# ScalarE logarithm and Newton step in the token stages, 39 tiles in the second mixtures, last values one step later

**Trace summary.** The page is one execution under the profiler, slowest core; times in us unless marked ns, Lnnn a source line. Parts: engine busy times, 40 slices in busy tenths (PEclk is TensorE's granted clock), DMA queues, the critical chain, the costliest instruction groups (busy, mean ns, idle before and its releaser), DMA issues. The chain is left out here.

```text
span 1740.3 us, 35890 instructions
## 1 busy us (share of the span) xinstructions
PE 1259.4 (72%) x11158; PEld 868.5 (50%) x11158; DVE 1099.0 (63%) x4020; ACT 760.2 (44%) x1560; POOL 886.0 (51%) x1164
## 2 busy tenths in 40 slices
PE   3339967988888884996335887588788788848870
PEld 2239954555554543995224776234343434347760
DVE  6634226888888753223885644588888988444445
ACT  1113225776666752221111222478877788512220
POOL 5745554354555423554774656434546555235560
PEclk9999986999999986998556999589998999869995
DMA  9312216544000001223224765100000000036655
GB/s 294 120 62 71 71 61 153 134 109 98 16 26 13 14 14 31 73 70 100 81 61 124 205 193 162 37 13 17 17 24 23 15 12 14 19 113 195 198 170 148
DMA packets 105376, 146.65 MB, mean 84 GB/s; under 512 B 14192, under 2 KB 84336, under 8 KB 105264
## 3 DMA queue, kind: packets, MB, share of 16 engines
q1 hardware_dynamic: 85824, 107.33, 22.7%
q0 software_dynamic: 17408, 35.82, 6.0%
q10 hardware_dynamic: 2032, 2.10, 0.4%
HBM read 80.79 MB, written 64.40 MB: 83 GB/s over the span
## 5 line engine op out<-in xcount | busy, mean ns | idle before, releaser
L1341 DVE TENSOR_REDUCE a_mx<-a_psS 128x2 f32<-128x512 f32 (+1 forms) x512 | 314.5, 618 | 69.6 <-PE a_psS L1856 59.7
L1653 ACT ACTIVATE a_PT<-a_psE 128x512 f32<-128x512 f32 (+1 forms) x512 | 275.5, 551 | 96.9 <-PE a_psE L1899 92.5
L1856 PE MATMUL a_psS<-a_KT,a_QT 54*128 54x256 bf16 (+1 forms) x1024 | 181.1, 273 | 55.1 <-DVE a_mx L1341 47.0
L1899 PE MATMUL a_psE<-a_QM,a_KT 56*128 56x256 bf16 (+1 forms) x1024 | 182.4, 270 | 15.5 <-issue 9.4
L2319 PE MATMUL e_psH<-e_rowsT,e_w 128*128 128x256 f32 x640 | 164.3, 402 | 39.4 <-DVE e_rowsT L2361 24.4
L2404 POOL DMA_INDIRECT slots_y<-e_y,e_ids x160 | 156.8, 980 | 46.6 <-issue 26.0
L2352 ACT ACTIVATE e_sg<-e_psH,e_w 128x256 f32<-128x256 f32 x160 | 67.2, 471 | 227.4 <-PE e_psH L2319 169.0
L1923 PE MATMUL a_psV<-a_PT,a_vx 128*32 128x256 f32 (+1 forms) x2048 | 160.5, 386 | 0.0
L2319 PEld LDWEIGHTS e_psH<-e_rowsT,e_w 128*128 128x128 f32 x640 | 120.0, 198 | 62.0 <-DVE e_rowsT L2361 25.7
L2232 POOL DMA_INDIRECT slots_y<-e_y,e_ids x128 | 124.7, 974 | 48.4 <-POOL e_ids L2230 28.9
L2186 ACT ACTIVATE e_hT<-e_psH 128x1024 f32<-128x1024 f32 x64 | 65.6, 1024 | 174.8 <-PE e_psH L2156 174.7
(11 more groups left out here) (357 smaller groups left out, 2962.4 us busy)
## 6 DMA issues: line engine op xcount, KB each, us to landing
e_w<-in_pack SPq DMA_DIRECT2D x80, 450.0 KB
slots_x<-tail SPq DMA_DIRECT2D x8, 2193.0 KB, 12.9
e_rows<-slots_x SPq DMA_DIRECT2D x80, 129.0 KB
e_rows<-spans_x SPq DMA_DIRECT2D x64, 129.0 KB
a_got<-slots_y SPq DMA_DIRECT2D x32, 256.0 KB
t_got<-slots_y SPq DMA_DIRECT2D x32, 256.0 KB, 2.7
slots_y<-e_y,e_ids POOLq DMA_INDIRECT x288
spans_x<-tail SPq DMA_DIRECT2D x4, 1032.0 KB, 9.9
```

The source lines that it names most:

```text
L1341: nc.vector.tensor_reduce(mx[u][:, t, 4 * g + r:4 * g + r + 3:2], psS[c % 2][:, :, 0:cols], AX, ALU.max).then_inc(s_max, 1)
L1653: nc.scalar.activation(PT[:, c % 4, :, q0:SEQ], psE[c % 2][:, :, q0:SEQ], ACT.Exp).then_inc(s_e, 1)
L1856: ins = nc.tensor.matmul(psS[c % 2][:, hh, 0:cols], QT[u][64 * r:64 * r + MAXR, k, t * P:(t + 1) * P], KT[u][64 * r:64 * r + MAXR, k, 0:co ...
L1899: ins = nc.tensor.matmul(psE[c % 2][:, hh, q0:SEQ], KT[u][64 * r:64 * r + MAXR + 2, k, kt * P:(kt + 1) * P], QM[u][64 * r:64 * r + MAXR + ...
```

**Timings so far.**

| what | value |
|---|---|
| time, median of 3 runs | 1750.58 us (1746.66 to 1755.21) |
| profiled execution: its own time, its span | 1742.29 us, 1740.3 us |
| TensorE, VectorE, ScalarE, GpSimd busy | 72%, 63%, 44%, 51% of the span |
| mean granted TensorE clock | 0.874 of full speed |

**Reference program.**

```python
x = x + 0.5 * L0_ffn(layernorm(x))       # top 2 of 8 experts with a capacity, gelu, 512 wide
x = x + L0_attn(layernorm(x))            # causal, rotary, decay bias, 16 heads of 8
x = x + 0.5 * L0_ffn(layernorm(x))
x = x + 0.5 * L1_ffn(layernorm(x))       # top 2 of 8 experts without a capacity, silu(a) * g
x = x + L1_attn(layernorm(x))            # full, 16 heads, q, k, v normalised for each head
x = x + 0.5 * L1_ffn(layernorm(x))
```

**Modification.** The inverse root in the token stages becomes `exp(-0.5 * ln(v))` on ScalarE with one Newton step on VectorE. ScalarE writes the two copies of the normalised rows and copies the gates. VectorE converts the row numbers straight into the tile that the scatter reads, with one semaphore for each of four buffers. The second mixtures run 39 tiles, the largest count that 8192 rows in eight groups can need. In the second attention the last two value units of a batch move into the next step, and their copy, the divisions and one operand copy move by a unit or so.

```diff
 MOE_TILES = (TOPK * TOKENS + E * (ROWS - 1)) // ROWS
 MOE_TILES += -MOE_TILES % TILES_HELD
+MOE_FULL = (TOPK * TOKENS - E) // ROWS + E
...
+    def act_root(self, act, b, u):
+        act.wait_ge(self.s_var, b + 1)
+        self.nc.scalar.activation(self.log[:, u, :], self.vare[:, u, :], ACT.Ln).then_inc(self.s_log, 1)
+        act.wait_ge(self.s_log, b + 1)
+        self.nc.scalar.activation(self.root[:, u, :], self.log[:, u, :], ACT.Exp, scale=-0.5).then_inc(self.s_root, 1)
+    def newton_pieces(self, dve, link, b, u):
+        nc = self.nc
+        def halved():
+            dve.wait_ge(self.s_root, b + 1)
+            dve.wait_ge(self.s_less, b + 1)
+            link.later(nc.vector.scalar_tensor_tensor(out=self.half[:, u, :], in0=self.root[:, u, :], scalar=-0.5,
+                                                      in1=self.root[:, u, :], op0=ALU.mult, op1=ALU.mult))
+        def by_variance():
+            link.sync()
+            link.later(nc.vector.tensor_tensor(self.log[:, u, :], self.half[:, u, :], self.vare[:, u, :], ALU.mult))
+        def refined():
+            link.sync()
+            link.later(nc.vector.scalar_tensor_tensor(out=self.rstd[:, u, :], in0=self.log[:, u, :], scalar=1.5,
+                                                      in1=self.root[:, u, :], op0=ALU.add, op1=ALU.mult))
+        def shifted():
+            link.sync()
+            nc.vector.tensor_tensor(self.shift[:, u, :], self.less[:, u, :], self.rstd[:, u, :],
+                                    ALU.mult).then_inc(self.s_shift, 1)
+        return halved, by_variance, refined, shifted
...
-            nc.vector.tensor_copy(self.rows0[:, w, :], self.rows_f[:, u, :]).then_inc(self.s_rows, 1)
+            if self.direct:
+                nc.vector.tensor_copy(self.rows[:, w, :], self.rows_f[:, u, :]).then_inc(self.s_rows_of[w], 1)
+            else:
+                nc.vector.tensor_copy(self.rows0[:, w, :], self.rows_f[:, u, :]).then_inc(self.s_rows, 1)
...
+        if self.direct:
+            pool.sem_inc(self.s_seen, 1)
+            pool.wait_ge(self.s_rows_of[w], 1)
+            pool.sem_clear(self.s_rows_of[w])
+            return
...
-                if route and has(s):
-                    route.norm.pool_rstd(pool, s, w % 2)
...
-                    route.pool_scatter(pool, chain, s - 2, (w + 2) % 4)
-                chain.restart()
+                    route.pool_scatter(pool, chain, s - 2, (w + 2) % 4, True)
...
                 if comb and has(s):
-                    comb.dve_add(dve, link, s, u, w)
+                    dve.wait_ge(comb.s_gate, s + 1)
+                    for k in range(TOPK):
+                        for t in range(TPB):
+                            comb.dve_add_one(dve, link, s, u, w, k, t)
...
+                    newton = route.norm.newton_pieces(dve, link, s - 1, 1 - u) if has(s - 1) else ()
+                    number = route.number(dve, link, s - 2, u, (w + 2) % 4, psP[u]) if has(s - 2) else ()
+                    for n in range(5):
+                        for piece in newton[n:n + 1] + number[n:n + 1]:
+                            piece()
                     if has(s - 1):
-                        route.dve_norm(dve, s - 1, 1 - u, (w + 3) % 4)
-                    if has(s - 2):
-                        for piece in route.number(dve, link, s - 2, u, (w + 2) % 4, psP[u]):
-                            piece()
+                        route.dve_ids(dve, s - 1, (w + 3) % 4)
                 link.restart()
...
         @block.scalar
         def _(act):
-            if not route:
-                return
-
             def step(s, w):
-                route.act_T(act, s, w % 2, psT[w % 2])
-                route.norm.act_second(act, s, w)
-
-            looped_steps(act, 0, 0, BATCHES, BATCHES - 1, step, 4)
-            route.act_end(act)
+                if comb and has(s + 2):
+                    comb.act_gate(act, s + 2, w % 2)
+                if route and has(s + 1):
+                    route.norm.act_root(act, s + 1, (w + 1) % 2)
+                if route and has(s):
+                    route.norm.act_rows(act, s, w % 2, w)
+                    route.act_T(act, s, w % 2, psT[w % 2])
+            if route:
+                nc.scalar.preload_act_table_set("natural_log_exp_and_others")
+            looped_steps(act, -2, 2, 14, 15, step, 4)
...
+        LATE = 0 if causal else 1
...
                 maxima(1, 2)
                 add(0, 1)
                 maxima(2, 3)
-                if has(s - 2):
-                    divide(s - 2, 0)
                 add(1, 0)
                 maxima(3, 4)
                 if has(s + 1):
                     split_a(s + 1, v)
+                if has(s - 2):
+                    divide(s - 2, 0)
                 maxima(4, 5)
                 add(1, 1)
                 maxima(5, 6)
+                do(stats, 0)
+                maxima(6, 7)
                 if has(s - 2):
                     divide(s - 2, 1)
-                do(stats, 0)
-                maxima(6, 7)
                 if has(s + 1):
                     split_b(s + 1, v)
                 do(stats, 1)
...
                 v = 1 - u
                 if has(s - 1):
                     queries_out(s - 1, v)
-                if has(s - 2):
-                    weighted_out(s - 2, u, 1)
                 def exps(lo, hi):
                     for c in range(lo, hi):
...
                             unit_exp(s - 1, c)
                 exps(0, 1)
+                if has(s - 2):
+                    weighted_out(s - 2, u, 1)
                 if has(s - 3):
                     route.norm.act_rows(act, s - 3, v, v)
                 exps(1, 2)
...
                 exps(6, 8)
                 if has(s + 2):
                     scaled_project_out(s + 2, u, 1)
+                exps(8, 9)
                 if has(s - 2):
                     divided_out(s - 2)
-                exps(8, 9)
                 if has(s + 1):
                     copies_of_b(s + 1, v)
                 exps(9, 10)
...
                     heads_rsqrt(s + 2)
                 if has(s + 1):
                     operands_out(s + 1, v, 1)
-                exps(14, 16)
+                exps(14, 15)
                 if has(s + 1):
                     operands_out(s + 1, v, 2)
+                exps(15, 16)
             step = causal_step if causal else full_step
...
             def side_work(s, u, n):
                 v = 1 - u
-                if n == 0 and has(s - 2):
+                if n == LATE and has(s - 2):
                     back(s - 2, u, 0)
                 if n == 0 and has(s + 2):
                     tiles(s + 2, u)
                 if n == 2 and has(s - 3):
                     routed_tiles(s - 3, v)
-                if n == 3 and has(s - 2):
+                if n == 3 + LATE and has(s - 2):
                     back(s - 2, u, 1)
                 if n == 3 and has(s + 2):
                     project(s + 2, 0)
                 if n == 5 and has(s - 3):
                     route.pe_L(pe, s - 3, v, psL)
-                if n == 6 and has(s - 2):
+                if n == 6 + LATE and has(s - 2):
                     divided(s - 2)
                 if n == 6 and has(s + 2):
                     project(s + 2, 1)
...
                     for hh in range(2):
                         for c in range(2):
                             scores(u, c, hh)
+                if has(s - 2):
+                    unit_v(s - 2, u, UNITS - 2)
+                    unit_v(s - 2, u, UNITS - 1)
                 if has(s - 1):
                     e_open(s - 1, 0)
                     for hh in range(2):
...
                     side_work(s, u, n)
                 if has(s + 1):
                     operands(s + 1, v, 3)
-                if has(s - 1):
-                    unit_v(s - 1, v, UNITS - 2)
-                    unit_v(s - 1, v, UNITS - 1)
             step = causal_step if causal else full_step
...
+    LOOPED = MOE_FULL // U * U
...
-            with sp.Fori(1, MOE_TILES // U) as i:
+            with sp.Fori(1, LOOPED // U) as i:
                 for u in range(U):
                     load(i * U + u, u, False)
+            for j in range(LOOPED, MOE_FULL):
+                load(j, j % U, False)
...
-            looped_steps(pe, -2, 8 if ahead else 4, 36, 39, step, U)
+            looped_steps(pe, -2, 8 if ahead else 4, LOOPED, MOE_FULL - 1, step, U)
...
```

More of the change, by code:

```diff
@@ L315, in __init__ @@
             self.s_ids = sem(f"{name}_ids")
+            self.log = sb(f"{name}_log", [P, 2, TPB], F32)
+            self.root = sb(f"{name}_root", [P, 2, TPB], F32)
+            self.half = sb(f"{name}_half", [P, 2, TPB], F32)
+            self.s_log = sem(f"{name}_log")
+            self.s_root = sem(f"{name}_root")
     def stats_pieces(self, dve, link, b, u):
@@ L387, with __init__ @@
 class Route:
-    def __init__(self, nc, keep, sb, sem, slots, has_bias, capacity, held=2):
-        self.held = held
```

(43 more changed lines are left out.)

**After the run.** Slower: a run takes 1.5% more time than it did.

The changed kernel takes 1777.29 us (median of 10 runs, 1762.80 to 1785.50) where the kernel before, on the same chip, takes 1747.95 us. The ratio is 1.0152, 95% interval 1.0115 to 1.0189: slower by 1.5%, and outside the range that was given. The profiled execution took 1770.54 us, with a span of 1768.8 us.

The account below looks back on a forecast made before the run. Stages run one behind the other, each summed by itself with its own pace-setter. Gains of 7 + 3 + 4 + 1 + 6 = 21 us, less 2 for what moves may give back, gave 1731 us, range 1714 to 1747.

Parts of the forecast that it names:

- the estimate of that loop: t0 and t1: loop from choice to next choice at 6.1 to 6.3 us a step, winning 4 us in t1, 1 in t0.
- the other side: Both token stages: loop through ScalarE at 7.5 us a step, giving back about 32 us, 1766 us; slower: chance 0.06.
- the prediction's list of links: Token stages: choice, Newton pieces among row numbers, rows on ScalarE, transpose, copy, logits, next choice; 6.1 to 6.3 us.
- The pace before: t1: a step lasts 6.7 us from gate copy to gate copy; in t0 GpSimd gave nearly the same pace.
- the other parts: Outside the loop of the two routing token stages: 16 us won, from second mixtures, last token stage and second attention.
- One tile fewer in each of the two second mixtures: Second mixtures: steady pipeline at 3.6 us a tile, one tile fewer in each of two stages saves about 7 us.
- The gate copy on ScalarE in the last stage: Last token stage, paced by VectorE: about 0.2 us a batch goes, 3 us in 16.
- The moves in the second attention: Second attention: K copy ahead of the last exponential starts scores some 0.4 us earlier, 6 us in 16 steps.

**Why the prediction was wrong.**

The forecast was 1731 us, faster by 1%; measured were 1777.29 us against 1747.95, a ratio of 1.0152. The main cause is a loop of dependences that the change closes in the two routing token stages, t0 and t1: each step's choice of experts, row numbers with the Newton step's small instructions among them, normalised rows on ScalarE, transpose, copy and logits follow one another, and only then comes the next choice. The steps went from 5.8 us to 7.45 us, and the two stages grew by 21.7 and 22.7 us in the traces. With only these two stages put back as they were the kernel took 0.9902 of the time before.

The step that failed is the estimate of that loop, together with the pace that it was compared with. The prediction saw the loop, put it at 6.1 to 6.3 us, a gain of about 5 us in the two stages, and named a loop of 7.5 us only as the other side, with 6% for a slower kernel. The trace has 7.57 us for one step of t0 and 7.43 and 7.46 us on average in t0 and t1. Three things explain the difference as far as it was resolved:

- The rows wait for two signals, the end of the shift (the Newton step's last instruction) and the copy of the token numbers, and the prediction's list of links had only the Newton step. In one step of t0, with logits at 64.35 us, the shift was done at 67.85 us, and the copy, which the change puts behind all row-number instructions, at 68.38. With the copy moved ahead of them and nothing else changed, the step fell from 7.43 to 6.97 us in t0 and from 7.46 to 6.74 in t1, and the ratio from 1.0152 to 1.0032 (the two ratios are from two chips).
- ScalarE writes both copies of the rows inside the loop, in 1.09 us and behind a hand-over from VectorE. VectorE had written only the first copy there, in 0.60 us, and ScalarE the second outside the loop. With the rows back on VectorE, and the copy of the token numbers ahead, a step took 6.26 us in t0 and 6.57 us in t1. The Trainium skill ("ScalarE: Activation LUTs", Rules for kernel authors) says to use VectorE rather than ScalarE for additions and multiplications, with a gain that it gives for bf16. The trace, in float32, shows no gain for each value: VectorE wrote 256 values a partition in its 0.60 us and ScalarE 512 in its 1.09 us.
- The Newton instructions wait their turn among the row numbers, which wait for the choice. The shift came 3.5 us after the logits. With the same instructions standing among statistics and choice, and the copy of the token numbers ahead, a step of t0 took 6.17 us on average and 5.34 us undisturbed, a step of t1 6.43 us, and the ratio was 0.9959, with every new operation still on its new engine. So order alone is enough to make the whole kernel faster than before. These two stages stayed some 6 and 8 us longer than before, and that remainder is only partly explained.

The pace before was also misread. The prediction took 6.7 us for t1 from one pair of gate copies, the longest of the 15 such distances in that trace, and nearly the same for t0. The means were 5.86 and 5.78 us, in t0 partly since its first steps ran at the pace of the loop alone, 4.56 us. Against 5.8 us even the loop of 6.1 to 6.3 us would have been a loss of 0.3 to 0.5 us a step. It is also why the named other side, whose 7.5 us was right, gave only 1766 us: it counted one microsecond more a step where there were 1.6. (By the prediction's own figures t1 would have won 0.4 to 0.6 us a step, not 0.3; that slip is small beside the rest.) So the kernel before had a loop 1.5 us shorter than GpSimd's pace of 6.1 us, and the change took work from GpSimd and drew the loop out past it. None of the three variants of the new order got these stages back to 5.8 us.

What came out near the forecast: the other parts. One tile fewer in each of the two second mixtures was put at 7 us, and the two stages took 8.7 us less (4.2 and 4.5); at 3.56 us a tile the tiles themselves account for 7.1. The gate copy on ScalarE in the last stage was put at 3 us and gave 2.1: an undisturbed batch went from 1.96 to 1.82 us. The moves in the second attention were put at 6 us, and that stage took 8.9 us less. Its mechanism is only partly shown. The copy of K now stands ahead of the last exponential, and VectorE's maxima waited 5.9 us less for scores over the stage (24.6 us before, 18.7 after), but at one boundary the wait fell only from 0.93 to 0.79 us, not by 0.4. The mean granted clock there was 0.88 where it had been 0.86, and no run took that part alone, so how much of the gain is the clock's stays open. Together with the two token stages put back the rest was worth 1.0%, 17 us of 1748 (10 to 24 by its interval), where the forecast had 16; that the sums lie so close is partly luck.

The causal attention, whose code did not change, took 435.9 us before and 440.0 after, and 427.7 us with the Newton instructions moved among statistics and choice, on the other chip. Its granted clock was 0.88, 0.87 and 0.90 in these three. Differences of that size between single traces are not the change's.

**What to carry to other kernels.**

Before moving work off an engine, lay the loop of dependences between two steps end to end, with every signal that each link waits for, and compare it with the fullest engine: work that leaves that engine is worth nothing once the loop is longer. Take the pace before from the mean of all steps, not from one. In a software pipeline the place of a small instruction in an engine's order can count more than its length: here a copy of 0.17 us, issued last instead of first, cost about 1% of the kernel (17.6 us in the two stages). Waits on all engines at once, with none of them full, were the sign of such a loop here.

**What the runs showed of the hardware.**

With the Newton instructions moved among statistics and choice, and the copy of the token numbers ahead, six of the fifteen steps of t0 took 6.8 to 8.4 us where the others took about 5.3, and in the one read here no dependence explains it. In the timeline, signals of VectorE arrive about 1.2 us late at ScalarE and TensorE, and each time close to the end of one of GpSimd's indirect-DMA instructions (70.68 to 71.64 us and 71.94 to 72.89 us):

```profile
70.30 0.16 DVE L410 TENSOR_TENSOR t_route_shift<-t_route_less,t_route_rstd 128x2 f32<-128x2 f32 x1
...
70.68 0.96 POOL L645 DMA_INDIRECT spans_x<-t_route_out,t_rows  x1 [0.30 <-issue]
71.54 0.19 DVE L539 TENSOR_TENSOR t_choice<-t_top_f,iota_e 128x32 bf16<-128x32 f32 x1 [0.94 <-DVE t_top_f L533]
71.63 1.09 ACT L420 ACTIVATE t_route_out<-x_res,t_route_shift,t_route_rstd 128x256 f32 x2 [1.17 <-DVE t_route_shift L410]
71.94 0.95 POOL L645 DMA_INDIRECT spans_x<-t_route_out,t_rows  x1 [0.30 <-issue]
72.98 0.19 PE L551 MATMUL t_psP<-t_choice,upper 128*128 128x16 bf16 x1 [4.43 <-DVE t_choice L539]
```

In t0 of that run TensorE starts 0.99 to 1.25 us after the end of the choice in four of the 16 batches. In t1 of that trace, and in both stages of the five other traces, it starts 0.05 to 0.07 us after it every time (176 batches).

The Trainium skill ("SBUF — State Buffer", section "SBUF: two separate sides") describes a port pair shared by VectorE and GpSimd as an exclusive lock: a VectorE operation with two SBUF inputs contends for it with a GpSimd operation that reads SBUF, and whichever starts first keeps it for its whole instruction. The choice has two SBUF inputs, and here it began 0.94 us late, near the end of the GpSimd instruction, which would fit that if the GpSimd instruction counts as one that reads SBUF; no run shows whether it does. But in the kernel before the same operation ran undisturbed inside such a GpSimd instruction, and TensorE followed it at once:

```profile
62.43 0.96 POOL L596 DMA_INDIRECT spans_x<-t_route_out,t_rows  x1 [0.31 <-issue]
62.55 0.18 DVE L498 TENSOR_TENSOR t_choice<-t_top_f,iota_e 128x32 bf16<-128x32 f32 x1
...
62.78 0.19 PE L510 MATMUL t_psP<-t_choice,upper 128*128 128x16 bf16 x1 [1.86 <-issue]
```

So a lock held for the whole instruction does not tell the two apart, and the cause of the late signals is open; no run was made for it.
